# Column attention as one joined step with three score tiles in flight, and output gates held by features

**Trace summary.** The page is one execution under the profiler, slowest core; times in us unless marked ns, Lnnn a source line. Parts: engine busy times, 40 slices in busy tenths (PEclk is TensorE's granted clock), DMA queues, the critical chain, the costliest instruction groups (busy, mean ns, idle before and its releaser), DMA issues. The chain is left out here.

```text
span 8614.3 us, 112394 instructions
## 1 busy us (share of the span) xinstructions
PE 6580.7 (76%) x38053; PEld 3398.6 (39%) x38053; DVE 4856.1 (56%) x11496; ACT 3514.4 (41%) x8218; POOL 1175.0 (14%) x1713
## 2 busy tenths in 40 slices
PE   4797876968678786778769786696876978677876
PEld 2243433434434443334434343343443434333443
DVE  2485644856367644666348564485635755367644
ACT  1164422735246342454325452364523625245342
POOL 0011101210022101121011110111101210012101
PEclk9898877978679787788778886798877978689787
DMA  1210012001020001200012001200103000020001
GB/s 49 55 30 1 16 33 67 16 12 25 13 68 16 15 21 33 55 8 16 21 38 59 1 16 33 67 16 1 30 19 67 16 15 21 23 66 9 16 21 35
DMA packets 239836, 245.28 MB, mean 28 GB/s; under 512 B 75228, under 2 KB 184096, under 8 KB 239040
## 3 DMA queue, kind: packets, MB, share of 16 engines
q1 hardware_dynamic: 229984, 221.70, 11.0%
q10 hardware_dynamic: 9216, 15.77, 0.7%
HBM read 158.74 MB, written 77.24 MB: 27 GB/s over the span
## 5 line engine op out<-in xcount | busy, mean ns | idle before, releaser
L833 DVE TENSOR_REDUCE partmax<-PS 114x1 f32<-114x342 f32 x5760 | 2617.5, 505 | 697.5 <-PE PS L707 552.2
L796 ACT ACTIVATE P<-PS 114x342 f32<-114x342 f32 x4192 | 1626.2, 460 | 1279.9 <-PE PS L727 877.6
L707 PE MATMUL PS<-k_pair,q_pair 96*114 96x342 bf16 (+1 forms) x1584 | 614.0, 431 | 353.4 <-PEq L52 202.8
L743 PE MATMUL PS<-P,vv 114*32 114x342 f32 x8384 | 821.8, 467 | 0.0
L796 ACT ACTIVATE gates<-PS 114x342 f32<-114x342 f32 x1424 | 553.3, 461 | 203.6 <-PE PS L727 173.7
L707 PE MATMUL PS<-FB 96*114 96x342 bf16 (+1 forms) x1584 | 539.4, 357 | 13.1 <-DVE partmax L833 11.8
L707 PEld LDWEIGHTS PS<-k_pair,q_pair 96*114 96x114 bf16 (+1 forms) x1584 | 245.2, 156 | 697.3 <-DVE partmax L833 328.6
L727 PE MATMUL PS<-q_pair,k_pair 99*114 99x342 bf16 (+1 forms) x1584 | 500.9, 326 | 0.0
L707 PE MATMUL PS<-tmp 96*114 96x342 bf16 (+1 forms) x1296 | 483.0, 412 | 16.7 <-DVE partmax L833 14.3
L727 PE MATMUL PS<-FB 99*114 99x342 bf16 (+1 forms) x1584 | 461.7, 323 | 8.2 <-ACT P L796 4.1
L727 PE MATMUL PS<-parts 99*114 99x342 bf16 (+1 forms) x1296 | 408.4, 318 | 61.3 <-ACT P L796 44.9
(11 more groups left out here) (477 smaller groups left out, 11418.5 us busy)
## 6 DMA issues: line engine op xcount, KB each, us to landing
P<-scr_w SPq DMA_DIRECT2D x384, 171.0 KB, 3.3
scr_qa<-parts SPq DMA_DIRECT2D x16, 384.8 KB, 5.7
scr_ka<-P SPq DMA_DIRECT2D x16, 384.8 KB, 6.5
scr_qa<-parts SPq DMA_DIRECT2D x24, 256.5 KB, 8.4
scr_ka<-P SPq DMA_DIRECT2D x24, 256.5 KB, 7.4
q_pair<-scr_qa SPq DMA_DIRECT2D x32, 192.4 KB, 3.9
tmp<-scr_qa SPq DMA_DIRECT2D x32, 192.4 KB, 5.4
scr_qa<-parts SPq DMA_DIRECT2D x8, 769.5 KB, 8.5
```

Source lines behind the costliest of these rows:

```text
L707: last = nc.tensor.matmul(o[:, 0:CW], q[0:rows_a, t // 3, PT * (t % 3):PT * (t % 3) + PT], chunk(k[0:rows_a], kc), start=True, stop=not (m ...
L743: last = nc.tensor.matmul(accumulator(s, u), vv[:, j, 32 * v:32 * v + 32], ring(m, u), start=(j == 0), stop=(j == n_keys(stages[s][1]) - 1))
L796: nc.scalar.activation(ring(m, u), PS[0:PT, n % 3, 0:CW], ACT.Exp).then_inc(raised, 1)
L833: nc.vector.tensor_reduce(part[:, s % 2, row_of(u), t % 3, kc:kc + 1], PS[0:PT, 3 + n % 3, 0:CW], AX.X, ALU.max).then_inc(taken, 1)
```

**Starting point.**

| What | Value |
|---|---|
| median of 3 runs | 8625.09 us (8619.26 to 8633.97) |
| profiled execution, its own time | 8615.87 us |
| its span | 8614.3 us |
| mean granted TensorE clock | 0.81 |
| TensorE busy | 6580.7 us (76%) |
| VectorE busy | 4856.1 us (56%) |
| ScalarE busy | 3514.4 us (41%) |
| GpSimd busy | 1175.0 us (14%) |
| column attention's core, first sequence, 1147.2 to 1203.8 us | TensorE busy 41.91 of 56.60 us |

**Reference program.**

```python
def _L3_attn_ref(x, Wq, Wk, Wv):
    q = x @ Wq.T
    k = x @ Wk.T
    v = x @ Wv.T
    mask = jnp.triu(jnp.ones((n, n), dtype=x.dtype), k=1)
    s = (jnp.einsum('bnd,bmd->bnm', q, k) - (1.0 - mask) * 10000000000.0) * scale
    s = jax.nn.softmax(s, axis=1)
    return jnp.einsum('bnm,bmd->bnd', s, v)
...
h = h + _L0_attn_ref(_layernorm(h, axis=-1), ...)   # out = layernorm(heads) * sigmoid(x @ Wg + bg) @ Wout
...
h = h + _L3_attn_ref(_layernorm(h, axis=-1), L3_attn_Wq, L3_attn_Wk, L3_attn_Wv)
```

**Change tried.** The six steps of column attention become one. Queries and keys come from one product with joined weights (`gWqk`, 128 columns), the chunks are normalised, transposed and multiplied as they come, and clearing of the upper half of `FA` moves to GpSimd at the step's start. The core takes key tiles in the order 0, 1, 3, 6, 2, 4, 7, 5, 8; tiles of 3, 2 and 1 banks have banks 0 to 2, 4 and 5, and 3; the weighing runs two tiles behind the scores, with three buffers of `P`. In the differential attention the gates are computed by features (6 products of 342 columns in place of 9 of 256), the multiplication behind the layer norm goes, and the copy out of PSUM of the transposed heads becomes a multiplication by the gates.

```diff
@@ differential head, TensorE and ScalarE
-                    for j in range(5):
+                    for j in range(6):
                         if j >= 3:
                             pe.wait_ge(valued, j - 2)
-                        for t in range(2 * j, min(2 * j + 2, NT)):
-                            last = nc.tensor.matmul(PS[0:PT, (20 + j) % 8, 256 * (t % 2):256 * (t % 2) + 256], tile(xT, t), W["aWg"][:, :], start=True, stop=True)
-                        last.then_inc(product, 1)
+                        half, c = j % 2, j // 2
+                        nc.tensor.matmul(PS[:, (20 + j) % 8, 0:CW], W["aWg"][:, 128 * half:128 * half + 128], chunk(xT, c), start=True, stop=True).then_inc(product, 1)
...
-                        nc.scalar.activation(own_gates[:, t0:t1, :], bank, ACT.Sigmoid).then_inc(gated, 1)
+                        nc.scalar.activation(chunk(own_gates[:, j % 2, :], j // 2), PS[:, (20 + j) % 8, 0:CW], ACT.Sigmoid).then_inc(gated, 1)
@@ behind the layer norm of the heads (GpSimd; the same on VectorE for the last stage)
-                                finish(nc.gpsimd.tensor_tensor(heads, heads, rows[2], ALU.mult))
@@ output projection, VectorE
-                        nc.vector.tensor_copy(chunk(turned_heads[:, n % 2, :], n // 2), PS[:, n, 0:CW]).then_inc(copied, 1)
+                        gate = chunk(own_gates[:, n % 2, :], n // 2)
+                        nc.vector.tensor_tensor(chunk(turned_heads[:, n % 2, :], n // 2), PS[:, n, 0:CW], gate, ALU.mult).then_inc(copied, 1)
@@ column attention
-            normed()
-            feature_products(2, lambda g, c: [(W[("gWq", "gWk")[g]][:, :], chunk(x64, c))], copy_chunk([q, k], 64), on="scalar", clear=[FA[64:128, :, :]])
-            token_products(64, lambda t: [(tile(x64, t), W["gWv"][:, :])],
-                           lambda t0, t1, tiles: nc.vector.tensor_copy(vv[:, t0:t1, 0:64], tiles))
-            mask_pad_values(vv[:, NT - 1, 0:64])
+                order = (0, 1, 3, 6, 2, 4, 7, 5, 8)
+                width = [NC if j == 0 else j // 3 + 1 for j in order]
+                def bank(i):
+                    return {3: 0, 1: 3, 2: 4}[width[i]]
...
+                    turn(pe, xn, normed, turned)
+                    for c in range(NC):
+                        low_landed(pe, c, x_low)
+                        nc.tensor.matmul(PS[:, 3 + c, 0:CW], W["gWqk"][:, :], chunk(xT[0:64], c), start=True, stop=True).then_inc(product, 1)
+                    for t in range(NT):
+                        last = nc.tensor.matmul(O(t), tile(xT[0:64], t), W["gWv"][:, :], start=True, stop=True)
+                        if t in (TPB - 1, NT - 1):
+                            last.then_inc(product, 1)
+                    def score(i):
+                        j = order[i]
+                        same = [p for p in range(i) if width[p] == width[i]]
+                        if same:
+                            pe.wait_ge(raised, same[-1] + 1)
...
+                    for i in range(NT + 2):
+                        if i < NT:
+                            score(i)
+                        if i >= 2:
+                            weigh(i - 2)
...
+                    normalise_chunks(dve, link, h[:, :, :], xn[:, :, :], variance, normed, True, 1e-5)
+                    take_low(dve, turned, x_low)
+                    for c in range(NC):
+                        dve.wait_ge(product, c + 1)
+                        nc.vector.tensor_copy(chunk(k[0:64], c), PS[64:128, 3 + c, 0:CW]).then_inc(k_taken, 1)
...
-                        if j >= 2:
-                            act.wait_ge(summed, j - 1)
+                        if i >= 3:
+                            act.wait_ge(summed, i - 2)
```

More of the change, by code:

```diff
@@ L92, in build @@
         for name, cols in (("cq", 64), ("ckv", 64), ("lq", 64), ("lqs", 64),
-                           ("lk", 64), ("lks", 64), ("lv", 64), ("lcv", 64), ("gWq", 64), ("gWk", 64), ("gWv", 64), ("fv", 32), ("fo", 64), ("router", 8)):
+                           ("lk", 64), ("lks", 64), ("lv", 64), ("lcv", 64), ("gWqk", 128), ("gWv", 64), ("fv", 32), ("fo", 64), ("router", 8)):
             W[name] = sb("w_" + name, [64, cols])
@@ L150, in build @@
         mod_b2, mod_br, out_bias = of_late(8018, 1), of_late(8019, 1), of_late(8020, 1)
-        own_gates = of_late(5714, 256 * NT)[0:PT].rearrange("p (t n) -> p t n", n=256)
+        own_gates = of_late(5714, 2 * TP).rearrange("p (a n) -> p a n", n=TP)
         routing_rows = tmp[0:8 * NT, 0, 0:PT]
@@ L185, in build @@
                  (W["lv"][:, :], A["L1_attn_Wv"]),
-                 (W["gWq"][:, :], A["L3_attn_WqT"]), (W["gWk"][:, :], A["L3_attn_WkT"]), (W["gWv"][:, :], A["L3_attn_WvT"]),
+                 (W["gWqk"][:, 0:64], A["L3_attn_WqT"]), (W["gWqk"][:, 64:128], A["L3_attn_WkT"]), (W["gWv"][:, :], A["L3_attn_WvT"]),
                  (W["fqk"][0:64, 0:64], A["L3_ffn_wqT"]), (W["fqk"][64:128, 0:64], A["L3_ffn_wqT_rotated"]),
@@ L841, in _ @@
                     if normed_heads:
-                        dve.wait_ge(finished, 5 * (NS - 1) + 1)
+                        dve.wait_ge(finished, 4 * (NS - 1) + 1)
                         heads, rstd, *rows = normed_heads[1](NS - 1)
@@ L846, in _ @@
                         link(nc.vector.tensor_tensor(heads, heads, rows[1], ALU.add))
-                        link(nc.vector.tensor_tensor(heads, heads, rows[2], ALU.mult))
         def over(ap, n):
@@ L1357, in _ @@
                     load_keys(act, buffers, scr_ka, 96, False)
-                    for j in range(5):
-                        t0, t1 = 2 * j, min(2 * j + 2, NT)
+                    for j in range(6):
                         act.wait_ge(product, 18 + j)
-                        bank = PS[0:PT, (20 + j) % 8, 0:256 * (t1 - t0)].rearrange("p (t n) -> p t n", n=256)
-                        nc.scalar.activation(own_gates[:, t0:t1, :], bank, ACT.Sigmoid).then_inc(gated, 1)
+                        nc.scalar.activation(chunk(own_gates[:, j % 2, :], j // 2), PS[:, (20 + j) % 8, 0:CW], ACT.Sigmoid).then_inc(gated, 1)
                 @block.gpsimd
@@ L1434, in operands_of @@
                 gamma, beta = (row[:, :].unsqueeze(1).unsqueeze(1).to_broadcast([PT, 3, 2, 32]) for row in (ln_g, ln_b))
-                return of_stage(s), rstd, gamma, beta, own_gates[:, 3 * c:3 * c + 3, 64 * g:64 * g + 64].rearrange("p t (i n) -> p t i n", i=2)
+                return of_stage(s), rstd, gamma, beta
             def combine(dve, link, g, c, O, free, spread):
@@ L2216, in column_attention, with scores_of @@
         def column_attention():
-            normed()
-            x64 = xT[0:64]
-            q, k = FA[0:64, 0, :], FA[0:64, 1, :]
-            feature_products(2, lambda g, c: [(W[("gWq", "gWk")[g]][:, :], chunk(x64, c))], copy_chunk([q, k], 64), on="scalar", clear=[FA[64:128, :, :]])
             q, k = FA[:, 0, :], FA[:, 1, :]
-            token_products(64, lambda t: [(tile(x64, t), W["gWv"][:, :])],
-                           lambda t0, t1, tiles: nc.vector.tensor_copy(vv[:, t0:t1, 0:64], tiles))
-            mask_pad_values(vv[:, NT - 1, 0:64])
-            with step("scores", "maxed", "raised", "divided", "summed", "linked") as (block, scores, maxed, raised, divided, summed, linked):
-                def banks(j):
-                    return NC if j == 0 else j // 3 + 1
+            with step("linked", "variance", "normed", "turned", "x_low", "cleared", "product", "q_taken", "k_taken", "valued",
+                      "scores", "maxed", "raised", "divided", "summed") as (
+                    block, linked, variance, normed, turned, x_low, cleared, product, q_taken, k_taken, valued,
+                    scores, maxed, raised, divided, summed):
+                order = (0, 1, 3, 6, 2, 4, 7, 5, 8)
+                width = [NC if j == 0 else j // 3 + 1 for j in order]
+                def bank(i):
+                    return {3: 0, 1: 3, 2: 4}[width[i]]
+                def scores_of(i):
+                    return PS[0:PT, bank(i):bank(i) + width[i], 0:CW]
                 def O(t):
@@ L2234, in _ @@
                 def _(pe):
[L2235 to L2242, removed]
-                        if j >= 2:
[L2244 to L2247, removed]
+                    turn(pe, xn, normed, turned)
[11 more added lines that the diff above has]
+                            pe.wait_ge(raised, same[-1] + 1)
+                        if i == 0:
+                            pe.wait_ge(cleared, 1)
+                        pe.wait_ge(k_taken, NC if i else 1)
+                        for c in range(width[i]):
+                            pe.wait_ge(q_taken, NC if i else c + 1)
+                            masked = j == 0 or c == width[i] - 1
+                            last = nc.tensor.matmul(PS[0:PT, bank(i) + c, 0:CW], tile(k, j), chunk(q, c), start=True, stop=not masked)
                             if masked:
@@ L2250, in _, with weigh @@
```

(54 more changed lines are left out.)

**Effect.** Run time went down by 3.3%.

The changed kernel takes 8341.37 us (median of 4 runs, 8332.57 to 8344.29) against 8622.17 us; the ratio is 0.9671, with a 95% interval of 0.9655 to 0.9688. The profiled execution took 8343.99 us, its span is 8342.5 us.

The account below looks back on a forecast made before the run. The prediction took column attention as a serial stretch of 76.0 us a sequence. About 8 us to the first scores, 32 of core and 1 of additions gave 41, saving 35 a sequence, 280 in all: 8345 us, range 8300 to 8420.

Parts of the forecast that it names:

- the stage is serial and passed once a sequence: Column attention: a serial stretch every sequence passes once, 76.0 us from the root of the variance to the last addition.
- the core would need about 32 us and 1 us for the additions: Column attention's core: about 32 us with the round trip covered nearly everywhere, then 1 us for two additions at the end.
- at most 31 us of work: Core: TensorE's work at full clock, 41.91 x 0.74, at most 31 us, less where pipelined tails no longer show as busy.
- the clock would be granted in the denser stream: Core: clock expected to reach 1.00, as it had at 1157 us of a less dense stream.
- the way to a slower kernel: Denser stage granted half clock, stages behind lose more than was won: about 8650 us; slower by over 0.2% had chance 0.02.
- half clock throughout: Column attention: with the clock at 0.50 throughout, a gain of 15 to 20 us a sequence would be left.
- the first scores would start about 8 us behind the root of the variance: Ahead of the core: joined chunks let the first scores start about 8 us behind the root instead of 19.5.
- the 4.3 us up to the end of the query and key products: Joined step: 4.3 us estimated from the root to these products' end; the value products keep their 3.7 us.
- nothing would be lost ahead of the root: Stretch ahead of the root of the variance: the prediction's sum had no term for a loss there.
- the gates by features lie in time that the head of that attention spends on waiting for its transfers: Differential attention's head: computing gates by features was claimed to fall within its waiting for transfers.
- the gates would give a few us in all: End of differential attention: one short VectorE multiplication goes, six copies become multiplications of about equal length; a few us in all.
- 35 us a sequence were forecast: Column attention: 41 us in place of 76, so 35 us a sequence, 280 us in all.

**Why the prediction was right, and where it missed.**

The main cause of the gain is the core of the column attention. It fell from 57.9 to 33.0 us a sequence because three tiles in flight, in an order in which no tile stands behind one of its own width, hide the 1.7 us that TensorE waited for each tile's division, and because TensorE, kept busy, was granted a clock of 0.92 in place of 0.71. With the new core alone in the kernel before, the ratio was 0.9771 and the stage took 58.9 us in place of 84.0; with the whole change it took 49.8.

Point by point:

- That the stage is serial and passed once a sequence, so that its gain arrives whole: right. The stage lost 273.5 us over the eight sequences and the span 271.8 us.
- That the core would need about 32 us and 1 us for the additions: right, it took 33.0 us with them. But the sum as written, at most 31 us of work (busy time times granted clock, 41.91 x 0.74), 2 us of waits and 2 us of slow clock, gives 32 only if the work is 28, and no row was given for the 3 us in between. The changed core's own terms are 27.9 us of work at full clock, 2.4 us lost at half clock, 1.7 us of waits and 1.0 us for the additions. The 31 was too high since 0.74 is the mean over idle time too, and most of that ran at full clock: of the 41.91 us busy 26.7 ran at half clock, which makes 28.6 us at full clock.
- That the clock would be granted in the denser stream: right, and the reason was tested. With unused matmuls put into TensorE's waits in the old core, and nothing else changed, the core fell from 57.9 to 47.8 us at a clock of 0.93. What was named as the way to a slower kernel, that the denser stage is granted half clock and the stages behind it lose clock too, did not come: the core's clock rose, and everything outside the stage took 7943.9 us against 7942.2. What was put on half clock throughout, a gain of 15 to 20 us a sequence that would be left, was too much: at half clock the 27.9 us of work would take 27.9 us more in place of the 2.4 us lost, which leaves about 9 of the 34.2 us (an estimate from these numbers). The Trainium skill, "TensorE: Matmul & The Clock Gate", Part 1, says that "the default state is throttled, and activity releases the throttle"; these runs agree, with 0.71 at 14.5 us idle in 57.9 and 0.92 at 2.7 us idle in 33.0.
- That the first scores would start about 8 us behind the root of the variance, with which the normalisation ends: too short. They start 9.4 us behind it. The term that was mis-sized is the 4.3 us up to the end of the query and key products, which took 5.9 (1120.81 to about 1126.7 us): the first of them starts 2.3 us behind the root, and then six passes of 342 columns need 0.57 us each, at half clock.
- That nothing would be lost ahead of the root: missed, as the sum had no term for it. The clearing that moved to the step's start holds up a VectorE scaling of 9 elements until it is over (1.01 us in place of 0.17), in every sequence. With the clearing behind the root the stage took 0.9 us less. The Trainium skill, "SBUF — State Buffer", section "Who interferes with whom", says that VectorE and GpSimd share a pair of SBUF ports, that scalings can take it and reductions cannot, and that the second to issue is fully blocked; the trace agrees, since the reduction beside the same clearing took its 0.76 us.
- That the gates by features lie in time that the head of that attention spends on waiting for its transfers: right. In the first sequence their products took 7.2 us in place of 4.1, and the step took 39.9 us a sequence in place of 40.0. That the gates would give a few us in all: not seen, and open. The multiplication behind the layer norm is gone (0.36 us), and four copies that became multiplications took 2.2 us as before; but the step with the output projection took 10.1 us a sequence against 9.6, and both differ between sequences by as much (9.2 to 10.4 us before, 9.4 to 10.5 after). The gates were not run alone. Everything outside the column attention took 7942.2, 7951.4 and 7942.0 us in the traces of three kernels with gates by tokens and 7912.6 to 7956.2 us in those of five with gates by features, so a few us can't be told from these runs.

Together: 35 us a sequence were forecast and 34.2 came. The 1.4 us missed ahead of the scores and the 0.8 to 0.9 us of the clearing went against the forecast; in its favour went 1.5 us, since it started from the first sequence, whose old core took 56.4 us, and the mean of the eight is 57.9. The misses are larger than the 0.8 us by which the forecast was off: that it came so near is partly luck.

**What to carry to other kernels.**

Where TensorE waits a little at every tile, count the wait twice: once as idle time, and once as the clock that it costs all the products around it. What the work needs when it is dense is the busy time at full clock plus half of the busy time at half clock (here 28.5 us of 43.4); the busy time times the stage's mean clock came out at 31 us in the first sequence, where 28.6 was right. Depth and the placing of buffers have to come together: two in flight with the new banks took 57.7 us and three in flight with neighbours of equal width 44.7, but three with an order that separates the widths took 33.0. When small work moves to the start of a step "beside" others, look at whether it holds up the engine on which the step then depends.

**What the runs showed of the hardware that was not expected.**

- The clock does not follow at once: TensorE was busy 8.94 of 9.39 us ahead of the core at 0.50 throughout, and the clock rose only within the next 5 us (0.63). In the old core it fell to half again although the longest wait was 2.3 us. Windows of the kernel before, first sequence: stretch, length, busy time and instructions of TensorE, its weight loads, VectorE, ScalarE and GpSimd, then the granted clock, the DMA share and GB/s:

```profile
1162.00:1167.00 5.00, 3.49 (x17) 2.09 (x15) 1.35 (x4) 0.92 (x2) 0.00 (x0) 1.00 0.00 0
1167.00:1172.00 5.00, 3.49 (x15) 2.34 (x14) 1.35 (x4) 0.92 (x2) 0.00 (x0) 0.79 0.00 0
1172.00:1177.00 5.00, 3.49 (x14) 2.80 (x14) 1.35 (x4) 0.92 (x2) 0.00 (x0) 0.50 0.00 0
```

- Equal instruction streams got unequal clocks: in the changed kernel with its key tiles in the order 0 to 8, the cores of the first three sequences took 42.0, 47.5 and 44.5 us at clocks of 0.91, 0.75 and 0.85. A stage whose clock goes up and down like this can't be timed from one sequence.
- More products made the kernel faster: 64 unused bf16 products of 342 columns in each sequence of the kernel before, put into TensorE's waits, took 10.1 us off the stage.
- The step behind the column attention, the head of the grouped attention, took 34.1 us in place of 33.1 although none of its instructions changed. It was 34.1 in the joined step with the old core too, 33.9 with the new core alone, and 33.2 with the gaps filled. In the first sequence its last store was issued 26.3 us behind its first VectorE instruction both before and after, and the loads of the keys began at 29.3 us before and 29.8 us after, so 0.5 us of it lies between the stores and the loads. Why was not tried.
